# Wide attention stages: one set of waits in front of both heads' scores

## The diff under test

The scores of an iteration's two heads are issued by one function. Its four waits stand in front of the first head and ask for what the second head needs: both keys read, the query of the second head read, and the shift of the head before the first (the bank of the second) done. The matmuls and their order are the same.

```diff
-            def wide_score(i, h):
-                n, u = HEADS * i + h, (HEADS * i + h) // 2
-                pe.wait_ge(front_read[0], front_use(0, f"wide{i} q{h}") + 1)
-                pe.wait_ge(key_read, n + 1)
+            def wide_scores(i, first):
+                u = (HEADS * i + first) // 2
+                pe.wait_ge(key_read, HEADS * i + first + 2)
                 pe.wait_ge(learned_key, u + 1)
-                wait_count(pe, w_shifted, n - 1)
-                for t in range(TILES):
-                    for j in range(2):
-                        ...
-                mm.then_inc(w_scored, 1)
+                wait_count(pe, w_shifted, HEADS * i + first)
+                pe.wait_ge(front_read[0], front_use(0, f"wide{i} q{first + 1}") + 1)
+                for h in (first, first + 1):
+                    for t in range(TILES):
+                        for j in range(2):
+                            ...
+                    mm.then_inc(w_scored, 1)
...
                     if it < HEADS and it % 2 == 0:
-                        for h in (it, it + 1):
-                            wide_score(i, h)
+                        wide_scores(i, it)
```

More of the change, by code:

```diff
@@ L838, in wide_query @@
                 mm.then_inc(front_full[0], 1)
-            def wide_score(i, h):
-                n, u = HEADS * i + h, (HEADS * i + h) // 2
-                pe.wait_ge(front_read[0], front_use(0, f"wide{i} q{h}") + 1)
-                pe.wait_ge(key_read, n + 1)
+            def wide_scores(i, first):
+                u = (HEADS * i + first) // 2
+                pe.wait_ge(key_read, HEADS * i + first + 2)
                 pe.wait_ge(learned_key, u + 1)
-                wait_count(pe, w_shifted, n - 1)
-                for t in range(TILES):
-                    for j in range(2):
[L850 to L853, removed]
-                mm.then_inc(w_scored, 1)
+                wait_count(pe, w_shifted, HEADS * i + first)
[3 more added lines that the diff above has]
+                        for j in range(2):
+                            at = (t // 2 * 2 + j) * KEYS
+                            mm = pe.matmul(score_banks[h % 2][HALVES[t % 2], at:at + KEYS],
+                                           q_wide[:, h % 2, t * P + j * SEQ:t * P + (j + 1) * SEQ],
+                                           key_store(u)[:, h % 2, 2 * t + j, :], start=True, stop=True)
+                    mm.then_inc(w_scored, 1)
             def wide_turn(i, h):
```

## What the kernel has to compute

```python
def _cross_attention(q_in, kv_in, wq, bq, wk, bk, wv, bv, wo, bo, bias_k, bias_v):
    qh = (q_in @ wq + bq).reshape(b, q_len, H, K)
    kh = (kv_in @ wk + bk).reshape(b, t, H, K)
    vh = (kv_in @ wv + bv).reshape(b, t, H, K)
    kh = jnp.concatenate([kh, jnp.broadcast_to(bias_k, (b, 1, H, K))], axis=1)
    vh = jnp.concatenate([vh, jnp.broadcast_to(bias_v, (b, 1, H, K))], axis=1)
    logits = jnp.einsum('bqhk,bthk->bhqt', qh, kh) / scale
    weights = jax.nn.softmax(logits, axis=-1)
    ctx = jnp.einsum('bhqt,bthk->bqhk', weights, vh).reshape(b, q_len, H * K)
    return ctx @ wo + bo
```

## The kernel as it stood

| | |
|---|---|
| time, median of 3 runs | 410.41 us (410.34 to 414.93) |
| profiled execution: time / span of its slowest core (core 2) | 412.26 us / 410.5 us |
| spans of the eight cores | 404.5 to 410.5 us |
| granted TensorE clock, core 2 | 0.987 |
| busy: PE / PEld / DVE / ACT / POOL | 386.1 / 339.7 / 242.6 / 242.2 / 127.1 us |
| two wide stages, 184 to 375 us: PE busy | 187.1 of 191 us |

### Its profile

The page is one execution under the profiler, slowest core; times in us unless marked ns, Lnnn a source line. Parts: engine busy times, 40 slices in busy tenths (PEclk is TensorE's granted clock), DMA queues, the critical chain, the costliest instruction groups (busy, mean ns, idle before and its releaser), DMA issues.

```text
span 410.5 us, 8394 instructions; the slowest of 8 cores (404.5 to 410.5 us)
## 1 busy us (share of the span) xinstructions
PE 386.1 (94%) x3234; PEld 339.7 (83%) x3234; DVE 242.6 (59%) x495; ACT 242.2 (59%) x456; POOL 127.1 (31%) x150
## 2 busy tenths in 40 slices
PE   6787999899899999999999999999989999999897
PEld 6786788787799876676899899899868889889897
DVE  6646776856684485645455634554646556576742
ACT  3747665557586575446565645646457565676762
POOL 2454644463113052112542634044404111111300
PEclk9869999999999999999999999999999999999999
DMA  7954233220032504100205332051001310311001
GB/s 187 263 160 149 80 108 137 66 77 2 2 122 83 209 0 155 51 2 1 79 2 180 136 121 75 7 178 53 2 0 53 105 51 2 103 54 53 2 2 51
DMA packets 9991, 32.42 MB, mean 79 GB/s; under 512 B 1312, under 2 KB 3168, under 8 KB 9952
## 3 DMA queue, kind: packets, MB, share of 16 engines
q1 hardware_dynamic: 9952, 31.88, 24.2%
HBM read 30.31 MB, written 0.52 MB: 75 GB/s over the span
## 4 chain that ended last, share of the span: by engine, by line
PE 63%; issue 20%; ACT 6%; DVE 4%; POOL 4%; DMA 3%; SPq 1%; POOLq 0%; ACTq 0%; DVEq 0%
PE bank L483 32%; PE bank L891 6%; PE bank L731 5%; PE bank L873 4%; DMA chain_raw<-in_chain 3%; POOL probs_wide L1783 2%; PE bank L786 2%; PE bank L634 2%; PE bank L851 2%; PE bank L805 2%; PE bank L467 1%; PE bank L863 1%; PE bank L603 1%; ACT q_block L1050 1%; PE bank L614 1%
## 5 line engine op out<-in xcount | busy, mean ns | idle before, releaser
L1783 POOL TENSOR_TENSOR probs_wide<-exp_wide,inv_sum 128x256 f32<-128x256 f32 x32 | 19.6, 613 | 120.6 <-DVE inv_sum L1599 120.6
L1310 DVE TENSOR_TENSOR chain_lo<-chain_raw,chain_hi 128x1024 fp32r<-128x1024 f32 x28 | 39.2, 1413 | 17.7 <-ACT chain_hi L990 17.7
L1208 ACT ACTIVATE q_wide<-bank,columns 128x512 f32<-128x512 f32 x32 | 22.0, 687 | 38.2 <-PE bank L483 38.0
L1736 POOL TENSOR_TENSOR kv_lo<-kv_raw,kv_hi 128x512 fp32r<-128x512 f32 x22 | 31.1, 1437 | 30.5 <-ACT kv_hi L996 30.5
L483 PE MATMUL bank<-xT_hi,chain_hi 128*128 128x256 f32 (+1 forms) x148 | 38.8, 344 | 1.6 <-ACT q_wide L1208 0.9
L990 ACT ACTIVATE chain_hi<-chain_raw 128x1024 fp32r<-128x1024 f32 x28 | 29.1, 1053 | 15.1 <-DMA chain_raw<-in_chain 8.9
L483 PE MATMUL bank<-xT_lo,chain_hi 128*128 128x256 f32 (+1 forms) x148 | 36.7, 329 | 0.1
L483 PE MATMUL bank<-xT_hi,chain_lo 128*128 128x256 f32 (+1 forms) x148 | 36.3, 327 | 0.0
L1714 POOL TENSOR_TENSOR rstd<-rstd,minus_half 128x2 f32<-128x2 f32 x14 | 10.2, 729 | 71.6 <-DVE rstd L1346 71.6
L891 PE MATMUL bank<-chain_hi,head_hi 128*128 128x256 f32 x104 | 30.3, 291 | 0.0
L483 PE MATMUL bank<-kv_hi,cT_hi 128*128 128x256 f32 x128 | 27.7, 298 | 2.0 <-ACT early_store L1007 2.0
(11 more groups left out here) (194 smaller groups left out, 1070.2 us busy)
## 6 DMA issues: line engine op xcount, KB each, us to landing
chain_raw<-in_chain SPq DMA_DIRECT2D x28, 512.0 KB, 4.3
kv_raw<-in_kv SPq DMA_DIRECT2D x11, 768.0 KB, 4.6
contexts<-in_kv SPq DMA_DIRECT2D x5, 768.0 KB, 4.2
v_there<-v_here SPq DMA_DIRECT2D x8, 128.0 KB, 3.5
rows<-in_rows SPq DMA_DIRECT2D x1, 640.0 KB, 10.1
contexts<-in_ctx SPq DMA_DIRECT2D x2, 256.0 KB, 3.5
x_norm<-in_xT SPq DMA_DIRECT2D x1, 512.0 KB, 7.8
early_store<-in_ctxT SPq DMA_DIRECT2D x1, 512.0 KB, 12.7
```

The costliest lines, as they stand in the source:

```text
L1208: nc.scalar.activation(q_wide[:, h % 2, :], front[0][:, :], ACT.Identity, bias=col(f"bq_w{i}", h)).then_inc(front_read[0], 1)
L1310: nc.vector.tensor_tensor(chain_lo[:, at, :], chain_raw[:, b % CHAIN_RAW, :], chain_hi[:, at, :].bitcast(F32), ALU.subtract).then_inc(chai ...
L1736: nc.gpsimd.tensor_tensor(kv_lo[:, at, part], raw_of(u)[:, part], kv_hi[:, at, part].bitcast(F32), ALU.subtract).then_inc(kv_low, 1)
L1783: nc.gpsimd.tensor_tensor(probs_wide[:, h % 2, :, :], exp_wide[:, h % 2, :, 0:SEQ], inv, ALU.mult).then_inc(w_normed, 1)
```

## Timing with the edit

The edit cost 1.5% of the run time.

The changed kernel takes 416.21 us (median of 4 runs), the kernel before 410.82 us (median of its 4 runs beside them); the ratio is 1.015 with a 95% interval of 1.0112 to 1.0189. It is slower by 4.6 to 7.8 us, best estimate 6.2 us, which is under 2%.

A forecast was written before the change was run, and what follows sets the result against it. The prediction took TensorE to bound the wide stages: ten pairs of heads, each 0.47 us later, add 4.7 us, for a forecast of 415.1 us, 1.1% more, with a range of 413.0 to 417.0 us.

The forecast's parts named there:

- TensorE is the bound, so a later start of its work is lost time: Wide stages: TensorE's matmul groups run back to back with little idle time behind, so nearly all 4.7 us is lost.
- The waits between the heads cost nothing where a piece lies in front: Pairs with a key or value piece before the scores: the query is already read, so the change gains nothing.
- A pair of heads with no key or value piece in front of its scores costs 0.47 us: Both heads wait for ScalarE's read of the second query, start at 338.26, and the turn starts 0.47 us later.
- Ten such pairs, 4.7 us: Of 16 iterations with scores, the second head waited for its query in 10; ten times 0.47 us is 4.7 us.
- The softmax of the first head has several iterations' work in front of its use: The first head's later softmax delays nothing, except in the first iterations, where some tenths of a microsecond may be added.
- The other side, 408 us: Waits TensorE has behind the scores absorb the later start; the 0.25 us gap in ten pairs is gained, 2.6 us.

## Review

### Why the prediction was right in its main mechanism and low in its size

Predicted were 415.1 us (413.0 to 417.0 us), 4.7 us more than before; measured were 416.21 us against 410.82 us, 6.2 us more by the ratio of the runs.

The main cause, shown: with the query's wait alone put back between the two heads the kernel took 410.94 us, against 416.21 us with the full change and 410.22 us for the kernel before, run beside it. TensorE, which bounds these stages, waits 0.87 us nine times for ScalarE to read the second head's query out of its bank. Before, the first head's scores ran during that read, and only a stop of 0.25 us in the weight loads (0.11 us in the matmuls) was left.

- *TensorE is the bound, so a later start of its work is lost time.* Right: the 6.04 us that the wide stages grew by in the trace agree with the 6.2 us by which the runs are slower and lie within their interval of 4.6 to 7.8 us, and nothing of it was given back in the program behind them.
- *The waits between the heads cost nothing where a piece lies in front.* Right: with the change made in those seven pairs only, the kernel took 410.43 us, a ratio of 0.9997 to before (0.998 to 1.0015).
- *A pair of heads with no key or value piece in front of its scores costs 0.47 us.* Close: 0.53 us in the traces. The missing 0.06 us is the order in which the waits are written. The prediction took the time from the end of the read to the load from the trace of before, 0.05 us; in the changed kernel the query's wait was written last and the same step took 0.11 us. With it written first the pair cost 0.47 us, as summed.
- *Ten such pairs, 4.7 us.* The count was one too high. Nine pairs have no piece in front. In the kernel before the weight loads of the scores stopped for the query ten times, but the tenth stop was in front of both heads, at a pair that has a piece, with matmuls still running; that pair cost 0.07 us. Nine times 0.53 and 0.07 are 4.86 us, so the two errors nearly cancelled, which is luck.
- *The softmax of the first head has several iterations' work in front of its use; only at the first iterations may some tenths of a microsecond be added.* This is the step that failed. The term was left out of the sum, and measured 1.21 us, at four places and not only at the beginning. The use, the turn, stands one iteration behind the scores, not several. In the middle of the second stage that was enough: in the kernel before, the first head's scores start at 337.42 us, its probabilities are ready at 341.16 and its turn starts at 344.31. At the ends of the stages less work lies between. The change moves the first head's scores by 0.94 us but the end of the pair by 0.53 us, so where TensorE already waits for the first head's softmax, up to 0.4 us more is lost.

  The four places, one by one. Behind the first pair of each stage the turn's wait for the probabilities went from 0.63 to 0.96 us. Behind the last pair of the second stage, a place that the prediction did not think of, it went from 0.25 to 0.58 us: the last pair has no further query projection between its scores and the turn, while the pair before it has the same output projections and a query projection of 1.4 us besides, and its turn waits for nothing. The fourth place, behind the second pair of the first stage, lost 0.32 us; 0.20 us of it is a wait of the attend for VectorE's read of an earlier head out of its bank, which follows ScalarE's read of the same bank, and that one comes after ScalarE's exponentials for the pair's first head.

  With the change in five pairs of the second stage only, all but its first two and its last, the waits for the probabilities stayed at 1.5 us in all and the kernel took 413.0 us; with the full change they are 2.5 us. What makes these four places lose time is read from the trace of the full change and from its absence in the middle pairs; no run had the change in the end pairs alone.
- *The other side, 408 us, by waits behind the scores taking up the delay.* It did not happen; the waits for the probabilities grew from 1.5 to 2.5 us, for the first head's softmax is what they wait for.

The predicted 4.7 us thus stand against 6.0 us in the trace, 4.8 us from the nine pairs, 0.07 us from the tenth and 1.2 us from the term that was left out.

### What to carry to other kernels

Waits that stand in front of a group make all of it wait for what only its last member needs. Before moving a wait forward, take from the trace when each awaited event arrives against the start of the first instruction that would now stand behind it: a wait for an event that has long arrived can be moved (it cost nothing in the seven pairs here), one whose producer was only just fed must stay with its consumer. And count the delay twice, once at the end of the group on the bounding engine, and once for the first member's consumers, whose own delay is larger, at the places where their results are waited for (here the ends of a pipeline, 1.2 of 6.0 us).

### What the runs showed of the hardware

The order in which several waits in front of one matmul are written changed how fast TensorE started after the last of them was met. In the kernel before and in the kernel with the query's wait written first, that wait is carried by the weight load itself, and the load starts 0.05 us after ScalarE's read ends. In the changed kernel the load carries the wait for the keys, which is written first there, and the query's wait is in a separate semaphore instruction ahead of the load, together with the wait for the learned key. That instruction is recorded 0.04 us after the read and takes 0.05 us, and the load starts 0.11 us after the read, the first matmul 0.03 us after that. The Trainium skill, "Perfetto Trace Analysis", section "Identifying Dependency Chains", says that instructions which wait for several engines may have semaphore instructions put in front of them for the further conditions; the traces here agree. In these kernels the wait written first was the one that the load carried, and a wait in the separate instruction cost 0.06 us more when it was the last to be met. Over both stages the order made 0.55 us of the trace (6.04 against 5.49 us), too little for the times to show (416.21 and 416.36 us).

The second thing: a stop of TensorE of 0.87 us, nine times over two stages, left the granted clock at 1.00, the level of 2.4 GHz, as the windows of the changed kernel show (start and end, us, busy time of each engine, clock, DMA share, GB/s):

```profile
184.00:279.00 95.00, 92.92 (x805) 83.24 (x802) 47.45 (x93) 54.29 (x97) 36.38 (x42) 1.00 0.24 84
279.00:380.00 101.00, 91.73 (x829) 81.59 (x829) 57.41 (x118) 59.58 (x108) 21.60 (x29) 1.00 0.15 47
```
